# A head loop written out, a copy written as a maximum, and one subtraction moved from VectorE to GpSimd

## The chip, the cores and the metric

The kernel runs on one core of one Trainium2 chip. The metric is the device time of one execution in microseconds (us). The inputs are float32, and the result is compared with a float32 reference, so most products are made from a high and a low half of each operand.

## The reference, cut to what matters

A sequence of 2048 tokens of width 256 goes through four sublayers, each followed by a residual sum and a layer norm.

```
x = layernorm(x + L0_attn(x))   # 16 heads of 128, rotary, causal, softmax
x = layernorm(x + L0_ffn(x))    # ternary weight, tanh ball projection
x = layernorm(x + L1_attn(x))   # 16 query heads, 4 key heads, window of 64
x = layernorm(x + L1_ffn(x))    # 16 experts, top 4, plus a shared expert

q, k, v = x @ wq, x @ wk, x @ wv      # of L0_attn, per head
q, k = rope(q), rope(k)
logits = q @ k.T / sqrt(128), causal
attn = softmax(logits) @ v @ wo, summed over the heads
```

Only the code of the first sublayer, the rotary attention, is changed.

## The kernel before, in words

All of the rotary attention is in `rotary_attention`. One head after another is computed, with all 2048 tokens in on-chip memory. The tokens are cut into 16 query tiles of 128 (index i), 8 pairs of tiles (index j) and, along the keys, blocks of 128. Every float32 operand of a product is held as a high part (type fp32r) and a low part (the rest), and a product is three matmuls: high by high, high by low, low by high.

The steps of one head, with the engine that makes each and the names in the profile:

- `split` (POOL, which is GpSimd): weights `w_raw` into `w_hi` and `w_lo`, once a head; `split_out` likewise for `wo`.
- `project c.x` (PE, which is TensorE; L569): 512 tokens of the queries (x = 0) or the keys (x = 1) into a PSUM bank, 8 times a head.
- `multiply` (DVE, which is VectorE; L758): times cosine into `direct`, times sine into `crossed`.
- `swap` (DMA from the SP queue): the halves of `crossed` change places, into `swapped`.
- `rotate` (POOL, L511): `direct` += `swapped`.
- `upper` (ACT, which is ScalarE; L672): `qk_hi` from `direct`. `lower` (L765, on DVE before): `qk_lo` = `direct` - `qk_hi`. `direct` has two buffers, so `multiply` of a part waits for `lower` of the part two before it.
- `scores i.p` (PE, L596 to L600): query tile i by up to eight key blocks, 24 pieces a head; `maximum` (DVE, L775) and `negate` (L781 to L786) find the row's largest score.
- `exponent` (ACT, L687): `probs`; `halve_high` (ACT, L696) and `halve_low` (POOL, L516) write `probs` as two float16 halves; `turn` (DMA) transposes these into `turned`.
- `widen_high` (ACT, L708) and `widen_low` (DVE, L797): the transposed halves as fp32r, `pT_hi` and `pT_lo`, four key blocks at a time, 20 chunks a head.
- `mix j.g` (PE, L616 to L618): the probabilities times the values, summed in the bank `PV`; `mix_high` (ACT, L717) and `mix_low` (DVE, L803) take it out as `a_hi` and `a_lo`; `mix_low` also adds the two partial sums of a row (L809) and inverts them.
- `out j` (PE, L629 to L631): times `wo`; `accumulate` (DVE, L818) adds it to `Y`, scaled.

Which step an engine takes next is not left to a scheduler. Five tables, `TENSOR_ORDER`, `SCALAR_ORDER`, `VECTOR_ORDER`, `POOL_ORDER` and `QUEUE_ORDER`, list the steps of one turn in the order in which the engine issues them; a plus sign marks a step of the next head, and a number behind a colon the first PSUM bank that the step takes. An engine issues in that order and waits at each step for its inputs, so a step that waits holds back all behind it. The turns of head 0 and of head 15 are written out; those between are a loop on every engine, in which each wait compares a semaphore with a register that is computed in the loop. The DMA queue on SP is written out for all heads.

Of the kernel before, what the change touches and what calls it, by code (L numbers as in the profile page):

```python
# [23 lines left out]
BANK = 512  # L24
# [67 lines left out]
def norm_stage(nc, core, name, nth=0, turns=0, xT_hi=None, xT_lo=None, xT=None, source=None, normalize=True, store=None,  # L92
# [151 lines left out]
    scores11.0:0 values2:5 scores11.1:6 mix3.0 out2:4 values3:5 scores12.0:0 mix3.1 scores12.1:2 scores13.0:4 out3:6  # L244
    mix4.0 scores13.1:0 mix4.1 scores14.0:2 mix4.2 scores14.1:4 project0.1:6+ scores15.0:0 mix5.0 out4:6 scores15.1:2
    mix5.1 project0.0:6+ mix5.2 project1.1:4+ project1.0:5+ out5:6 mix6.0 mix6.1 mix6.2 mix6.3 scores0.0:6+
    scores1.0:4+ scores2.0:3+ scores3.0:5+ out6:0 project2.1:6+ project2.0:4+ mix7.0 project3.1:0+ project3.0:6+
    scores4.0:2+ scores5.0:4+ mix7.1 mix7.2 scores6.0:2+ scores7.0:0+ mix7.3 values0:4+ scores8.0:2+ out7:5 mix0.0+
    scores8.1:6+ scores9.0:0+ values1:4+ scores9.1:6+ mix1.0+ out0:5+ scores10.0:2+ scores10.1:4+ mix2.0+ mix2.1+
    out1:6+"""  # L250
SCALAR_ORDER = """
    exponent10.0 halve_high9.1 mix_high2 exponent10.1 halve_high10.0 values_high2 halve_high10.1 widen_high3.1
    exponent11.0 halve_high11.0 values_high3 widen_high4.0 exponent11.1 mix_high3 widen_high4.1 exponent12.0
    halve_high11.1 widen_high4.2 exponent12.1 halve_high12.0 exponent13.0 halve_high12.1 halve_high13.0 mix_high4
    exponent13.1 widen_high5.0 exponent14.0 exponent14.1 halve_high13.1 widen_high5.1 widen_high5.2 halve_high14.1
    widen_high6.0 exponent15.0 halve_high14.0 upper0.1+ mix_high5 halve_high15.0 widen_high6.1 exponent15.1
    widen_high6.2 upper0.0+ widen_high6.3 halve_high15.1 mix_high6 exponent0.0+ exponent1.0+ halve_high0.0+
    widen_high7.0 halve_high1.0+ exponent2.0+ upper1.1+ exponent3.0+ upper1.0+ halve_high2.0+ halve_high3.0+
    widen_high7.1 widen_high7.2 upper2.1+ exponent4.0+ halve_high4.0+ exponent5.0+ widen_high7.3 halve_high5.0+
# [61 lines left out]
def rotary_attention(nc, core, consts, wqkv, wo, xT_hi, xT_lo, meanwhile):  # L321
# [7 lines left out]
    for steps in (TENSOR, SCALAR, VECTOR, POOL, QUEUE):  # L329
        for sooner in (1, 0):  # L330
            for name, which, ahead in steps:
                if ahead == sooner:
                    place[name, which] = PER[name]
                    PER[name] += 1
# [1593 lines left out]
```

## Time and profile before

| | us |
|---|---|
| three runs, median | 2162.62 |
| three runs, lowest and highest | 2161.67, 2165.07 |
| the profiled execution | 2164.3 |
| its span, first to last instruction | 2162.5 |
| mean granted TensorE clock in the profile | 0.963 |

The span is what the profile's views cover; 1.8 us of the profiled execution lie around it. Busy time of an engine is the time in which one of its instructions ran, without register, branch and semaphore instructions. Matmuls overlap, so a busy PE has some slack inside it. PEld is the weight load of TensorE.

### The profile page before, as it was taken

The page shows a single profiled execution, that of the slowest core. Times are in us where ns is not written, and L with a number is a line of the kernel's source. Part 1 is how long each engine was busy: PE and PEld are TensorE (multiplying, and loading weights), DVE is VectorE, ACT ScalarE, POOL GpSimd, SP SyncE. Part 2 cuts the span into 40 slices and gives each one's busy share as a digit, 9 for nine tenths or more (in the row PEclk, how much of TensorE's full clock was granted, in tenths as well). Part 3 has the DMA queues.
Part 4 walks back from the last instruction along what each step waited for, and adds up shares of the span by engine and source line. Part 5 has one row for each costly group of instructions (what it writes and reads, how often), then busy time and mean ns, then how long its engine had stood idle before and what let it go on. Part 6 is the DMA issues. An engine that isn't in the chain of part 4 may idle for free. (4 is left out here: it accounts for less than half of the span.)

```text
span 2162.5 us, 41004 instructions
## 1 busy us (share of the span) xinstructions
PE 1908.8 (88%) x12784; PEld 1680.5 (78%) x12784; DVE 1705.1 (79%) x3488; ACT 1365.7 (63%) x2756; POOL 1095.3 (51%) x715
## 2 busy tenths in 40 slices
PE   5998999999999999999989999975699999987971
PEld 4887878878788787887877878874599999984751
DVE  3898898998989989898898898976656666666825
ACT  2777777777777677777777777763455656553120
POOL 2666666767666666666666766740223222220061
PEclk8999999999999999999999999996799999998996
DMA  5676666665767666676666675750111120005065
GB/s 123 128 134 125 136 137 125 136 134 117 148 120 138 129 122 135 121 137 136 124 133 127 128 142 115 139 111 8 52 39 33 32 53 18 21 13 180 1 170 145
DMA packets 633315, 230.63 MB, mean 107 GB/s; under 512 B 585275, under 2 KB 605499, under 8 KB 633235
## 3 DMA queue, kind: packets, MB, share of 16 engines
q1 hardware_dynamic: 630163, 225.46, 50.5%
q0 software_dynamic: 3072, 4.20, 1.0%
q8 instruction: 40, 0.66, 0.1%
q14 instruction: 40, 0.33, 0.0%
HBM read 34.80 MB, written 10.49 MB: 21 GB/s over the span
## 5 line engine op out<-in xcount | busy, mean ns | idle before, releaser
L516 POOL TENSOR_TENSOR l_halves<-l_probs,l_halves 128x1024 f16<-128x1024 f32 (+7 forms) x384 | 649.2, 1702 | 390.7 <-ACT l_halves L696 390.7
L797 DVE CAST l_pT_lo<-l_turned 128x1024 fp32r<-128x1024 f16 (+1 forms) x320 | 400.8, 1256 | 15.1 <-PE PV L618 13.6
L616 PE MATMUL PV<-l_pT_hi,l_v_hi 128*128 128x256 f32 (+1 forms) x1152 | 334.2, 290 | 51.3 <-DVE l_pT_lo L797 22.1
L687 ACT ACTIVATE l_probs<-S,l_neg_max 128x1024 f32<-128x1024 f32 (+3 forms) x224 | 224.7, 1003 | 173.8 <-DVE l_neg_max L786 171.4
L617 PE MATMUL PV<-l_pT_lo,l_v_hi 128*128 128x256 f32 (+1 forms) x1152 | 325.8, 283 | 0.0
L618 PE MATMUL PV<-l_pT_hi,l_v_lo 128*128 128x256 f32 (+1 forms) x1152 | 325.1, 282 | 0.0
L696 ACT ACTIVATE l_halves<-l_probs 128x1024 f16<-128x1024 f32 (+7 forms) x384 | 306.6, 803 | 24.9 <-DMA l_turned<-l_halves 22.0
L708 ACT ACTIVATE l_pT_hi<-l_turned 128x1024 fp32r<-128x1024 f16 (+1 forms) x320 | 306.4, 968 | 24.0 <-PE PV L618 20.2
L616 PEld LDWEIGHTS PV<-l_pT_hi,l_v_hi 128*128 128x128 f32 x1152 | 221.1, 192 | 71.9 <-issue 46.4
L775 DVE TENSOR_REDUCE l_part_max<-S 128x1 f32<-128x1024 f32 (+3 forms) x224 | 242.5, 1082 | 20.6 <-PE S L600 14.7
L511 POOL TENSOR_TENSOR l_direct<-l_direct,l_swapped 128x512 f32<-128x512 f32 x128 | 200.6, 1567 | 104.3 <-DMA l_swapped<-l_crossed 104.3
L617 PEld LDWEIGHTS PV<-l_pT_lo,l_v_hi 128*128 128x128 f32 x1152 | 220.8, 192 | 2.2
L618 PEld LDWEIGHTS PV<-l_pT_hi,l_v_lo 128*128 128x128 f32 x1152 | 220.5, 191 | 0.0
L1131 POOL TENSOR_TENSOR l_probs<-l_probs,l_row_inv 128x512 f32<-128x512 f32 x64 | 66.6, 1040 | 301.4 <-DVE l_row_inv L1354 301.4
L596 PE MATMUL S<-l_qk_hi 128*128 128x512 f32 (+3 forms) x432 | 171.7, 397 | 5.5 <-ACT l_probs L687 5.4
L597 PE MATMUL S<-l_qk_lo,l_qk_hi 128*128 128x512 f32 (+3 forms) x432 | 162.8, 377 | 0.0
L598 PE MATMUL S<-l_qk_hi,l_qk_lo 128*128 128x512 f32 (+3 forms) x432 | 162.5, 376 | 0.0
L672 ACT ACTIVATE l_qk_hi<-l_direct 128x512 fp32r<-128x512 f32 x128 | 80.7, 630 | 95.8 <-POOL l_direct L511 93.7
L581 PE MATMUL TP<-l_w_hi,xT_lo 128*128 128x128 f32 x512 | 140.7, 275 | 0.0
L581 PE MATMUL TP<-l_w_lo,xT_hi 128*128 128x128 f32 x512 | 140.7, 275 | 0.0
L1316 ACT ACTIVATE l_probs<-l_masked,l_neg_max 128x128 f32<-128x128 f32 x256 | 99.8, 391 | 64.0 <-DVE l_neg_max L1365 64.0
L581 PE MATMUL TP<-l_w_hi,xT_hi 128*128 128x128 f32 x512 | 138.3, 270 | 0.0
(270 smaller groups left out, 5517.4 us busy)
## 6 DMA issues: line engine op xcount, KB each, us to landing
l_swapped<-l_crossed SPq DMA_DIRECT2D x256, 128.0 KB, 2.4
l_w_raw<-in_wqkv SPq DMA_DIRECT2D x16, 384.0 KB, 4.4
l_turned<-l_halves SPq DMA_TRANSPOSE x384, 4.2
moe_wgu<-in_w_gu SPq DMA_DIRECT2D x16, 352.0 KB
routed<-moe_zeros SPq DMA_DIRECT2D x4, 1024.0 KB, 8.5
moe_y_routed<-routed SPq DMA_DIRECT2D x8, 512.0 KB, 7.4
l_late_hi<-l_v_hi SPq DMA_DIRECT2D x28, 128.0 KB, 2.3
l_late_lo<-l_v_lo SPq DMA_DIRECT2D x28, 128.0 KB, 2.4
```

The lines of the kernel that those rows point to most:

```text
L511: pool.tensor_tensor(direct[:, n % 2, :], direct[:, n % 2, :], swapped[:, n % 2, :], ALU.add).then_inc(rotated, 1)
L516: pool.tensor_tensor(halves[:, n % 3, 0:m, 1, :], probs[:, n % 3, 0:m * P].rearrange("p (n c) -> p n c", c=P), halves[:, n % 3, 0:m, 0, :] ...
L581: last = pe.matmul(out[:, m * P:(m + 1) * P], y[:, k, toks], w[:, k, 2 * HD:QKV], start=(n == 0), stop=(n == len(parts) - 1))
L596: pe.matmul(to, qk_hi[:, 0, q], qk_hi[:, 1, keys], start=True, stop=False)
L616: pe.matmul(PV[:, cols], v_hi[:, k, :], hi, start=(k == 0), stop=False)
L617: pe.matmul(PV[:, cols], v_hi[:, k, :], lo, start=False, stop=False)
L618: last = pe.matmul(PV[:, cols], v_lo[:, k, :], hi, start=False, stop=(k == 2 * j + 1))
L687: act.activation(probs[:, n % 3, 0:piece_blocks(i, p) * P], scores_of(i, p), ACT.Exp, bias=neg_max[:, i:i + 1], scale=SCALE0, accum_out=pa ...
L696: act.activation(halves[:, n % 3, 0:m, 0, :], probs[:, n % 3, 0:m * P].rearrange("p (n c) -> p n c", c=P), ACT.Copy).then_inc(halved_high, 1)
L708: act.activation(pT_hi[:, CHUNKS.index((j, g)) % 2, 0:m, :], turned[:, SHARES.index((j, g // 2)) % 3, start:start + m, 0, :, :].rearrange( ...
L775: dve.tensor_reduce(part_max[:, i, p:p + 1], scores_of(i, p), AX.X, ALU.max).then_inc(part_max_done, 1)
L797: dve.tensor_copy(pT_lo[:, CHUNKS.index((j, g)) % 2, 0:m, :], turned[:, SHARES.index((j, g // 2)) % 3, start:start + m, 1, :, :].rearrange ...
```

## The change

It touches the rotary attention alone.

- `widen_low` makes `pT_lo` by a reduction that takes the maximum over an axis of one element, instead of a copy. The value is the same.
- `lower` is issued by POOL instead of DVE, with the same operands.
- The sum of the two partial row sums is made by two operations on one column each, with the second part as a scalar per partition, instead of one operation that adds two tensors of two columns.
- The loop over the heads is written out on all engines, so every wait is for a constant.
- All five tables have a new order, and the steps that belong to the next head end at another place.

```diff
-                dve.tensor_copy(pT_lo[:, CHUNKS.index((j, g)) % 2, 0:m, :],
-                                turned[:, SHARES.index((j, g // 2)) % 3, start:start + m, 1, :, :].rearrange("p n r c -> p n (r c)")
-                                ).then_inc(pT_lo_done, 1)
+                dve.tensor_reduce(pT_lo[:, CHUNKS.index((j, g)) % 2, 0:m, :],
+                                  turned[:, SHARES.index((j, g // 2)) % 3, start:start + m, 1, :, :].rearrange("p n r c -> p n (r c)").unsqueeze(3),
+                                  AX.X, ALU.max).then_inc(pT_lo_done, 1)
...
-            def lower(head, c, x):
-                cols = slice(c * BANK, (c + 1) * BANK)
-                dve.wait_ge(upper_done, due(head, 0, "upper", c, x))
-                dve.tensor_tensor(qk_lo[:, x, cols], direct[:, PARTS.index((c, x)) % 2, :], qk_hi[:, x, cols].bitcast(F32),
-                                  ALU.subtract).then_inc(lower_done, 1)
...
+            def lower(head, c, x):
+                cols = slice(c * BANK, (c + 1) * BANK)
+                pool.wait_ge(upper_done, due(head, 0, "upper", c, x))
+                pool.tensor_tensor(qk_lo[:, x, cols], direct[:, PARTS.index((c, x)) % 2, :], qk_hi[:, x, cols].bitcast(F32),
+                                  ALU.subtract).then_inc(lower_done, 1)
...
-                    dve.tensor_tensor(row_sum[:, two], part_sum[:, two, 0], part_sum[:, two, 1], ALU.add).then_inc(sum_done, 1)
-                    dve.wait_ge(sum_done, at(head[0], 4, 4 * head[1] + j - 3))
+                    for i in (2 * j, 2 * j + 1):
+                        dve.tensor_scalar(row_sum[:, i:i + 1], part_sum[:, i, 0:1], part_sum[:, i, 1:2], 1.0,
+                                          ALU.add, ALU.mult).then_inc(sum_done, 1)
+                    dve.wait_ge(sum_done, at(head[0], 8, 8 * head[1] + 2 * j - 6))
...
-            turn(-1, (1,))
-            turn(0, (0, 1))
-            with dve.Fori(1, H0 - 1) as h:
-                turn(h, (0, 1))
-            turn(H0 - 1, (0,))
+            for h in range(-1, H0):
+                turn(h, aheads_of(h))
...
-    halve_low5.0+ rotate3.1+ rotate3.0+ halve_low6.0+ halve_low7.0+ split_out+ halve_low8.0+ halve_low8.1+
-    halve_low9.0+"""
+    halve_low7.0 halve_low8.0 halve_low8.1 lower3.0 halve_low9.0 halve_low9.1 halve_low10.0 halve_low10.1 split+
```

DVE, in the part of a turn in which the queries and keys of the next head are made. Before, inside the loop; the names are those of the steps above.

```order
307 L795 REGISTER_ALU
308 L797 CAST l_pT_lo<-l_turned 128x1024
309 L765 TENSOR_TENSOR l_qk_lo<-l_direct,l_qk_hi 128x512
310 L753 REGISTER_ALU
311 L758 TENSOR_TENSOR l_direct<-TP,l_cosT 128x512
312 L758 TENSOR_TENSOR l_crossed<-TP,l_sinT 128x512
313 L765 TENSOR_TENSOR l_qk_lo<-l_direct,l_qk_hi 128x512
314 L753 REGISTER_ALU
315 L758 TENSOR_TENSOR l_direct<-TP,l_cosT 128x512
316 L758 TENSOR_TENSOR l_crossed<-TP,l_sinT 128x512
```

The same part of a turn on DVE in the changed kernel:

```order
346 L793 TENSOR_REDUCE l_pT_lo<-l_turned 128x1024 x2
347 L816 SCALAR_TENSOR_TENSOR Y<-S,l_row_inv,Y 128x256 x2
348 L760 TENSOR_TENSOR l_direct<-TP,l_cosT 128x512
349 L760 TENSOR_TENSOR l_crossed<-TP,l_sinT 128x512
350 L760 TENSOR_TENSOR l_direct<-S,l_cosT 128x512
351 L760 TENSOR_TENSOR l_crossed<-S,l_sinT 128x512
352 L793 TENSOR_REDUCE l_pT_lo<-l_turned 128x1024
353 L771 TENSOR_REDUCE l_part_max<-S 128x1
```

The subtractions into `qk_lo` and the register operations are gone from DVE, and the two multiplies of a part are no longer kept apart by them.

POOL, in the same part of a turn, before:

```order
108 L516 TENSOR_TENSOR l_halves<-l_probs,l_halves 128x3x128
109 L515 REGISTER_ALU
110 L516 TENSOR_TENSOR l_halves<-l_probs,l_halves 128x4x128
111 L510 REGISTER_ALU
112 L511 TENSOR_TENSOR l_direct<-l_direct,l_swapped 128x512
113 L515 REGISTER_ALU
114 L516 TENSOR_TENSOR l_halves<-l_probs,l_halves 128x5x128
115 L511 TENSOR_TENSOR l_direct<-l_direct,l_swapped 128x512
116 L515 REGISTER_ALU
117 L516 TENSOR_TENSOR l_halves<-l_probs,l_halves 128x6x128
```

POOL, in the changed kernel:

```order
341 L525 TENSOR_TENSOR l_halves<-l_probs,l_halves 128x3x128
342 L525 TENSOR_TENSOR l_halves<-l_probs,l_halves 128x4x128
343 L514 TENSOR_TENSOR l_direct<-l_direct,l_swapped 128x512
344 L519 TENSOR_TENSOR l_qk_lo<-l_direct,l_qk_hi 128x512
345 L514 TENSOR_TENSOR l_direct<-l_direct,l_swapped 128x512
346 L525 TENSOR_TENSOR l_halves<-l_probs,l_halves 128x5x128
347 L525 TENSOR_TENSOR l_halves<-l_probs,l_halves 128x6x128
348 L519 TENSOR_TENSOR l_qk_lo<-l_direct,l_qk_hi 128x512
```

The subtractions into `qk_lo` stand between the rotations and the low halves of the probabilities, so a low half can have one more POOL operation ahead of it.

PE, around the output projection `out5` in a turn, before:

```order
1041 L569 MATMUL TP<-xT_hi,l_w_lo 128x512
1042 L622 REGISTER_ALU
1043 L555 REGISTER_ALU
1044 L629 MATMUL TP<-l_wo_hi,l_a_hi 128x256
1045 L630 MATMUL TP<-l_wo_lo,l_a_hi 128x256
1046 L631 MATMUL TP<-l_wo_hi,l_a_lo 128x256
1047 L629 MATMUL TP<-l_wo_hi,l_a_hi 128x256
1048 L630 MATMUL TP<-l_wo_lo,l_a_hi 128x256
1049 L631 MATMUL TP<-l_wo_hi,l_a_lo 128x256
1050 L605 REGISTER_ALU
1051 L616 MATMUL PV<-l_pT_hi,l_v_hi 128x256
```

The same output projection in the changed kernel, which stands between two projections of the next head:

```order
1561 L577 MATMUL TP<-xT_hi,l_w_lo 128x512
1562 L637 MATMUL S<-l_wo_hi,l_a_hi 128x256
1563 L638 MATMUL S<-l_wo_lo,l_a_hi 128x256
1564 L639 MATMUL S<-l_wo_hi,l_a_lo 128x256
1565 L637 MATMUL S<-l_wo_hi,l_a_hi 128x256
1566 L638 MATMUL S<-l_wo_lo,l_a_hi 128x256
1567 L639 MATMUL S<-l_wo_hi,l_a_lo 128x256
1568 L577 MATMUL TP<-xT_hi,l_w_hi 128x512
```

Before, `out5` takes bank 6 of the PSUM, which holds the product of `project0.0` until its multiply is done; in the new table `out5` takes bank 3, which a score piece held. The register operations ahead of the waits are gone.

## Rows read from the trace of the kernel before

**Rows 1.** The page: busy time, and the granted clock and DMA by slices.

```profile
PE 1908.8 (88%) x12784; PEld 1680.5 (78%) x12784; DVE 1705.1 (79%) x3488; ACT 1365.7 (63%) x2756; POOL 1095.3 (51%) x715
...
PEclk8999999999999999999999999996799999998996
```

**Rows 2.** Busy time of each engine by stage: start, end and length, then engines.

```profile
core 0: us, PE busy (x) PEld busy (x) DVE busy (x) ACT busy (x) POOL busy (x), PEclk, DMA share, GB/s
0.00:96.00 96.00, 69.06 (x386) 58.90 (x387) 54.51 (x94) 47.29 (x84) 40.66 (x37) 0.88 0.57 122
96.00:1465.00 1369.00, 1260.80 (x8378) 1114.47 (x8376) 1218.68 (x2025) 1013.17 (x1721) 897.45 (x549) 1.00 0.67 130
1465.00:2163.00 698.00, 578.93 (x4022) 507.13 (x4022) 431.94 (x1370) 305.20 (x952) 157.16 (x130) 0.91 0.22 59
```

**Rows 3.** The same view of 200 to 1400 us, and the weight split there.

```profile
200.00:1400.00 1200.00, 1111.65 (x7394) 981.04 (x7395) 1081.49 (x1799) 893.75 (x1526) 800.06 (x492) 1.00 0.67 131
...
L493 POOL TENSOR_TENSOR l_w_hi<-l_w_raw,l_zero x13: 1465/1469/1476, 270.6 to 1330.1; 128x768 fp32r<-128x768 f32 x13
```

**Rows 4.** What PE waited for, 200 to 1400 us: total us, times, longest.

```profile
PE PV L616 <- DVE l_pT_lo L797: 20.5, 14, 1.5
PE TP L629 <- DVE l_crossed L758: 18.4, 14, 1.3
PE PV L616 <- issue: 13.7, 13, 1.1
PE TP L629 <- DVE l_a_lo L803: 12.0, 14, 0.9
PE TP L629 <- issue: 11.6, 14, 0.9
PE PV L616 <- DVE l_v_lo L770: 6.4, 14, 0.5
```

**Rows 5.** DVE by form, 200 to 1400 us: busy us, mean ns, idle before.

```profile
L797 DVE CAST l_pT_lo<-l_turned 128x1024 fp32r<-128x1024 f16 x218 | 288.1, 1321 | 5.0 <-PE PV L618 5.0
L775 DVE TENSOR_REDUCE l_part_max<-S 128x1 f32<-128x1024 f32 x122 | 148.2, 1215 | 4.6 <-PE S L598 4.2 <-PE S L600 0.4
L765 DVE TENSOR_TENSOR l_qk_lo<-l_direct,l_qk_hi 128x512 fp32r<-128x512 f32 x112 | 106.9, 955 | 16.2 <-ACT l_qk_hi L672 14.1
...
L797 DVE CAST l_pT_lo<-l_turned 128x512 fp32r<-128x512 f16 x55 | 61.3, 1114 | 0.2
...
L783 DVE TENSOR_SCALAR l_row_max<-l_part_max 128x1 f32<-128x1 f32 x106 | 21.9, 206 | 1.9
L809 DVE TENSOR_TENSOR l_row_sum<-l_part_sum 128x2 f32<-128x2 f32 x55 | 21.5, 391 | 0.0
```

**Rows 6.** DVE lines over the whole span: min/median/max ns.

```profile
L765 DVE TENSOR_TENSOR l_qk_lo<-l_direct,l_qk_hi x128: 671/692/2526, 38.6 to 1398.1; 128x512 fp32r<-128x512 f32 x128
...
L758 DVE TENSOR_TENSOR l_direct<-TP,l_cosT x112: 677/692/693, 32.3 to 1386.9; 128x512 f32<-128x512 f32 x112
```

**Rows 7.** Timeline of DVE, then of POOL, 1050 to 1058 us: start, length.

```profile
1051.15 2.19 DVE L797 CAST l_pT_lo<-l_turned 128x1024 fp32r<-128x1024 f16 x1 [0.38 <-PE PV L618]
...
1057.13 0.69 DVE L797 CAST l_pT_lo<-l_turned 128x1024 fp32r<-128x1024 f16 x1
...
1050.65 2.14 POOL L516 TENSOR_TENSOR l_halves<-l_probs,l_halves 128x1024 f16<-128x1024 f32 x1 [1.34 <-ACT l_halves L696]
1055.37 0.68 POOL L516 TENSOR_TENSOR l_halves<-l_probs,l_halves 128x256 f16<-128x256 f32 x1 [2.58 <-ACT l_halves L696]
```

**Rows 8.** POOL: two forms in 200 to 1400 us, then two lines over the span.

```profile
L516 POOL TENSOR_TENSOR l_halves<-l_probs,l_halves 128x1024 f16<-128x1024 f32 x135 | 302.4, 2244 | 133.4 <-ACT l_halves L696 133.4
L511 POOL TENSOR_TENSOR l_direct<-l_direct,l_swapped 128x512 f32<-128x512 f32 x112 | 177.5, 1585 | 74.5 <-DMA l_swapped<-l_crossed 74.5
...
L511 POOL TENSOR_TENSOR l_direct<-l_direct,l_swapped x128: 1259/1719/1851, 36.6 to 1391.3; 128x512 f32<-128x512 f32 x128
L1075 POOL TENSOR_TENSOR l_wkv_lo<-l_wkv_raw,l_wkv_hi x4: 1262/1292/1302, 1516.6 to 1809.1; 128x512 fp32r<-128x512 f32 x4
```

**Rows 9.** Two reductions of the last sublayer with many short groups.

```profile
L1754 DVE TENSOR_REDUCE moe_above<-moe_greater 128x256 f32<-128x4096 bf16 x1 | 4.4, 4408 | 0.0
L1736 DVE TENSOR_REDUCE moe_total<-moe_exps 128x16 f32<-128x256 f32 x1 | 0.4, 420 | 0.5 <-ACT moe_exps L1670 0.5
```

**Rows 10.** Two stretches as long as a turn: written out, and in the loop.

```profile
90.00:178.00 88.00, 82.02 (x552) 72.91 (x551) 78.93 (x135) 66.22 (x113) 59.94 (x37) 1.00 0.70 132
1000.00:1088.00 88.00, 81.67 (x545) 72.04 (x544) 79.06 (x132) 65.42 (x113) 58.60 (x37) 1.00 0.67 131
```

**Rows 11.** Instruction packets by DMA queue in the first of those stretches.

```profile
q8 instruction: 4, 0.07, 0.3%
q14 instruction: 4, 0.03, 0.1%
```

More of the change, by code:

```diff
@@ L243 @@
 TENSOR_ORDER = """
[L244 to L248, printed above, removed]
@@ L275 @@
[L275 to L280 removed]
+    out0:1 mix1.0 scores9.1:4 values2:5 out1:6 mix2.0 mix2.1 scores10.0:0 scores10.1:4 scores11.0:2 out2:5 mix3.0
@@ new lines @@
+    scores11.1:6 values3:5 mix3.1 scores12.0:0 scores12.1:2 scores13.0:5 project0.1:4+ mix4.0 out3:1 scores13.1:2
+    mix4.1 mix4.2 scores14.0:0 scores14.1:5 project0.0:4+ scores15.0:2 mix5.0 out4:4 scores15.1:0 project1.1:5+
+    mix5.1 mix5.2 project1.0:4+ project2.1:6+ out5:3 project2.0:5+ mix6.0 project3.1:2+ mix6.1 mix6.2 mix6.3
+    scores0.0:4+ scores1.0:3+ scores2.0:6+ scores3.0:1+ out6:0 mix7.0 project3.0:4+ values0:3+ mix7.1 scores4.0:0+
+    mix7.2 scores5.0:5+ mix7.3 scores6.0:0+ scores7.0:2+ scores8.0:5+ mix0.0+ out7:1 scores8.1:0+ values1:4+
@@ L531, in turn @@
                         rotate(head, *which)
+                    elif name == "lower":
+                        lower(head, *which)
                     else:
@@ L538, in _ @@
             pool.wait_ge(zeroed, 5)
-            turn(-1, (1,))
-            turn(0, (0, 1))
-            with pool.Fori(1, H0 - 1) as h:
-                turn(h, (0, 1))
-            turn(H0 - 1, (0,))
+            for h in range(-1, H0):
+                turn(h, aheads_of(h))
         @block.tensor
@@ L549, in open_bank @@
                 h = head[0]
-                body = LOOP if not isinstance(h, int) else LAST if h == H0 - 1 else h
+                body = LAST if h == H0 - 1 else min(h, LOOP)
                 for other, of, back in held_by[body, name, which]:
@@ L657, in _ @@
             pe.wait_ge(tables_done, 5)
-            turn(-1, (1,))
-            turn(0, (0, 1))
-            with pe.Fori(1, H0 - 1) as h:
-                turn(h, (0, 1))
-            turn(H0 - 1, (0,))
+            for h in range(-1, H0):
+                turn(h, aheads_of(h))
         @block.scalar
@@ L741, in _ @@
                 act.activation(sinT[rows_of, 3 * BANK:T], PV[rows_of, :], ACT.Copy, scale=sign).then_inc(tables_done, 1)
-            turn(-1, (1,))
-            turn(0, (0, 1))
-            with act.Fori(1, H0 - 1) as h:
-                turn(h, (0, 1))
-            turn(H0 - 1, (0,))
+            for h in range(-1, H0):
+                turn(h, aheads_of(h))
         @block.vector
@@ L828, in turn @@
                         multiply(head, *which)
-                    elif name == "lower":
-                        lower(head, *which)
                     elif name == "values_low":
@@ L848, in _ @@
             dve.tensor_copy(cosT[:, :], S[:, :, :].rearrange("p b c -> p (b c)")).then_inc(tables_done, 1)
-            turn(-1, (1,))
-            turn(0, (0, 1))
-            with dve.Fori(1, H0 - 1) as h:
-                turn(h, (0, 1))
-            turn(H0 - 1, (0,))
+            for h in range(-1, H0):
+                turn(h, aheads_of(h))
 def ball_projection(nc, core, weight, scale, xT_hi, xT_lo, meanwhile):
```

61 lines of the change are left out of this document (31 added, 30 removed).

## Prediction

> **What bounds the kernel now.** I read the page first: PE has the largest share, DVE is next, and the clock line is at full speed through most of the run [rows 1]. Then the stages: the heads fill 96 to 1465 us, and in these 1369 us PE is busy 1260.8 us at a granted clock of 1.00 and DVE 1218.7 [rows 2]. The fill ahead (96 us) and the 698 us behind are left as they are. A turn takes 88.3 us: the weight split of one head follows that of the one before by (1330.1 - 270.6) / 12 [rows 3]. So 200 to 1400 us holds 1200 / 88.3 = 13.6 turns, and a turn has PE busy for 81.8 us, DVE 79.6, ACT 65.8, POOL 58.9 [rows 3].
>
> PE is idle 6.5 us a turn. The waits say for whom [rows 4]: before the probabilities-times-values products for `pT_lo` or `v_lo` of DVE, before the output projection for `crossed` and `a_lo` of DVE. The four DVE rows add to 57.3 us, and the two of "issue" (25.3 us) stand before the same two lines. Nothing but DVE is ever late for long. The reader is to see an engine that is 90% busy, issues strictly in order, and makes a nearly full PE wait some 14 times for each of these rows, once a turn.
>
> Why DVE is so full is the next view. The copy of 128x1024 takes 1321 ns in the mean and that of 128x512 1114 ns, hardly less for half the work; the subtraction into `qk_lo` takes 955 ns [rows 5] with a median of 692 and a longest of 2526, while the multiply of the same size, one input from PSUM, never leaves 677 to 693 [rows 6]. The timeline shows the rule: a copy that starts at 1051.15, inside a POOL operation that ends at 1052.79, takes 2.19 us; one that starts at 1057.13, when POOL does nothing, takes 0.69 [rows 7]. DVE instructions that copy from on-chip memory, or read two tensors from it, stand still until POOL's current operation is over. A maximum over scores in PSUM has 1215 ns in the mean of 122 [rows 5], a fixed length.
>
> **The page that speaks against the change.** VectorE: DVE Perf Modes, section on the perf-mode tier table, of the Trainium skill, says that a copy inside SBUF may run at two or four elements a cycle and a reduction at one only; by it `pT_lo` would cost 1.21 instead of 0.69 us, 0.52 us more for each long chunk. The trace has the 0.69 [rows 7], but the mean of 1321 ns [rows 5] is above 1.21. SBUF — State Buffer, section "Who interferes with whom", of the same skill, says that a DVE instruction in a two-port mode and GpSimd lock each other out and that a reduction on trn2 never does; rows 6 and 7 agree on the lock, and no run here yet shows a reduction out of on-chip memory beside POOL.
>
> **The change part by part, a turn.**
>
> The maximum over one element. No row has it. From the nearest rows: 256 groups of 16 elements, 4096 in all, take 4408 ns, and 16 groups of 16 take 420 [rows 9], so 1.04 ns an element and about 150 ns fixed, and many groups cost nothing beside their elements. I take 1.21 us for 1024 and 0.68 for 512. The 218 and 55 copies of 13.6 turns are 16 and 4 a turn: before 16 x 1.321 + 4 x 1.114 = 25.6 us, after 16 x 1.21 + 4 x 0.68 = 22.1. DVE gains 3.5. The bound above: if a group of one element costs two cycles, 1.04 ns more for each of 18432 elements, 19.2 us a turn. Below: the 0.69 of the free copy, 16 x 0.52 us less than I take. I stay near the reductions.
>
> `lower` on POOL. DVE loses 8 x 0.955 = 7.6 us. POOL gains eight operations like its own of the same shape and types, 1292 ns in the median where DVE does not disturb it [rows 8]: 10.3 us.
>
> The row sums: 391 ns in the mean [rows 5], four a turn, 1.6 us; two operations on one column at 206 ns [rows 5], four times, 1.6 us. Nothing in the sum, but a wait of up to the length of a POOL operation ahead of the reciprocal goes.
>
> DVE then has 79.6 - 3.5 - 7.6 = 68.5 us a turn.
>
> POOL. It loses time too where DVE holds the shared path: rotate has 1585 ns in the mean and 1259 at best, the 1024-wide half 2244 in the mean [rows 8] and 2.14 in the timeline [rows 7]. Eight rotates at 0.3 and ten halves at 0.1 are 3.4 us back. So 58.9 + 10.3 - 3.4 = 65.8 us. ACT stays at 65.8. In a turn of 82 us each of these is about 80% busy, and DVE 84%.
>
> The written-out heads. Head 0 was written out before and the middle heads were not: over equal 88 us PE is busy 82.0 in the one and 81.7 in the other, with 552 and 545 matmuls [rows 10]. The constant waits and the straight code are worth nothing there, and the four instruction packets of q8 that the written-out stretch needs [rows 11] cost nothing either. I take zero. What covers it is that the sequencers run ahead; if each of these fetches stalled PE by 1 us, 4 x 14 = 56 us would be lost, and that end is inside the range.
>
> The new order. On PE `out5` no longer waits for a bank that a multiply on DVE must free. On DVE the multiplies come sooner, since no subtraction stands ahead of them. On POOL a low half can stand behind one more 1.29 us operation; behind it wait the transposing DMA and, later, both widenings. The order itself I cost at nothing, since the list gives no time.
>
> **The sum.** DVE's lateness is what PE waits for, and DVE is given 11.1 us a turn against PE's 6.5 us of idle time, so PE becomes the bound and the gain is cut off by PE's own work. PE idle in the heads is 1369 - 1260.8 = 108.2 us [rows 2]. Its busy time has slack too, as matmuls overlap; PE's weight loads say how much at most: 1200 - 981.0 = 219 us idle [rows 3], of which much is normal. I take 120 us as what could be won and let one sixth of it remain as small waits: 100 us. From the profiled execution's 2164.3 us that gives 2064; the median of the runs is 1.7 us below it, so **2062 us**. A turn should then take about 82 us.
>
> **The rivals.**
>
> - Smaller gain. The new order leaves about half of PE's waits, for exponents or transposes in place of `pT_lo`: for it speaks that ACT already waits on others and the chains through DMA are long; against it, that four rows of DVE head the list [rows 4]. Half of 108 us is won: 2164.3 - 54, about 2110.
> - POOL takes the place of DVE. Eight subtractions ahead of low halves, if half of them come through to PE: 4 x 1.29 = 5.2 us a turn of the 6.5 come back, 1.3 x 15.5 turns are 20 us: about 2142. If seven of eight come through, 9 us a turn, the kernel is slower by 2.5 x 15.5 = 39 us. Against: 20% of POOL is free.
> - Slower, by the maximum alone: at two cycles an element DVE has 68.5 + 19.2 = 87.7 us of work a turn. It was idle for 88.3 - 79.6 = 8.7 us a turn before; with that the turn is 96.4 us, and 8.1 x 15.5 = 126 us are lost: 2290. It decides from where the 3.5 + 7.6 = 11.1 us saved are eaten: 11.1 us / 18432 elements = 0.60 ns, so from 1.64 ns an element. Against it stand the 4408 ns [rows 9].
> - The change does nothing, as PE's waits come from elsewhere: 2162.
>
> **How the numbers follow.** Forecast (2025 to 2090) 0.60; more than that won 0.04; smaller gain (2090 to 2130) 0.16; POOL half on the path 0.06; within 0.2%, which is about what a measurement of this kernel can tell from no change, 0.03; slower by POOL 0.05; slower by the maximum 0.06. Faster by more than 0.2% is then 0.86, the same 0.03, slower 0.11. The range from 2025 to 2145 holds 0.82; it includes the lost fetches (2062 + 56 = 2118), and the cheaper maximum leads to no other time, since PE is the bound.
>
> **What the profile after would show.** `pT_lo` at one length of 1.21 and 0.68 us, whatever POOL does, or at twice that if the third rival holds. `qk_lo` on POOL at 1.29, rotate at 1.29 instead of 1.59. DVE at about 84% of a turn, POOL at 80%, PE near 97 to 98% busy with its waits for DVE nearly gone, and 82 us from one weight split to the next. I am wrong if DVE's fullness was not why PE waited: then DVE is emptier and PE waits as long as before, for other names.

## The result: 35 us faster, a third of the forecast

The changed kernel takes 2127.89 us (median of 4 runs, 2124.39 to 2132.3) against 2163.24 of the kernel before (2161.67 to 2165.07). The ratio is 0.9834, 95% interval 0.9816 to 0.9852. The forecast was 2062, so 35 us were won where 100 were expected. The profiled execution has a span of 2123.6 us.

### The profile after

The page, busy time and instruction packets over the whole run; this answers to [rows 1].

```profile
PE 1906.6 (90%) x12784; PEld 1689.8 (80%) x12784; DVE 1530.3 (72%) x3424; ACT 1359.6 (64%) x2756; POOL 1153.3 (54%) x843
PEclk7999999999999999999999999996799999999996
q8 instruction: 97, 1.59, 0.3%
q14 instruction: 79, 0.64, 0.1%
```

DVE has 175 us less to do than before and PE the same. The kernel before fetched 40 packets on each of q8 and q14 in the whole run.

Busy time from 200 to 1300 us, a stretch that lies in the heads in every kernel of this study (stretch, length, then engines as in [rows 2]; the granted clock stands behind POOL, then the DMA share). First the kernel before, then the changed one:

```profile
200.00:1300.00 1100.00, 1019.20 (x6771) 898.74 (x6771) 991.82 (x1646) 817.47 (x1395) 732.00 (x450) 1.00 0.67 131
```
```profile
200.00:1300.00 1100.00, 1047.21 (x6979) 933.44 (x6977) 870.40 (x1638) 834.46 (x1434) 794.92 (x565) 0.99 0.74 135
```

DVE went from 90% busy to 79%, PE from 93% to 95%; the step foretold 97 to 98%.

The two operations that no row had shown, from 200 to 1300 us (busy us, mean ns, idle before), DVE and then POOL:

```profile
L793 DVE TENSOR_REDUCE l_pT_lo<-l_turned 128x1024 fp32r<-128x1024 f16 x205 | 247.1, 1216 | 106.6 <-DMA l_turned<-l_halves 68.2 <-issue 20.2 <-PE PV L626 18.0
L793 DVE TENSOR_REDUCE l_pT_lo<-l_turned 128x512 fp32r<-128x512 f16 x51 | 34.7, 681 | 1.0 <-PE PV L626 1.0
L519 POOL TENSOR_TENSOR l_qk_lo<-l_direct,l_qk_hi 128x512 fp32r<-128x512 f32 x104 | 133.8, 1292 | 9.6 <-ACT l_qk_hi L677 9.6
L514 POOL TENSOR_TENSOR l_direct<-l_direct,l_swapped 128x512 f32<-128x512 f32 x103 | 133.2, 1293 | 115.5 <-DMA l_swapped<-l_crossed 115.3
```

All four are as forecast: 1.21 and 0.68 us, 1.29, and the rotation at 1.29 where [rows 8] have 1.585. But the first row's idle time is new. DVE now stands 68.2 us for a transposing DMA; before, the same copies waited 5.0 us in all, and for PE [rows 5].

What PE waited for, 200 to 1300 us (total us, times, longest), then what ACT waited for, the last line being that of the kernel before:

```profile
PE S L604 <- ACT l_probs L692: 18.1, 21, 1.8
PE TP L604 <- DVE l_v_lo L766: 11.0, 12, 1.8
PE PV L624 <- ACT l_pT_hi L713: 9.0, 13, 1.3
PE S L637 <- DVE l_a_lo L799: 6.9, 6, 1.7
...
ACT l_halves L701 <- DMA l_turned<-l_halves: 127.4, 106, 3.4
ACT l_halves L696 <- DMA l_turned<-l_halves: 17.9, 13, 2.1
```

Of the rows of [rows 4] those for `pT_lo` and `crossed` are gone, and those for `a_lo` and `v_lo` are left. ACT heads the list, and ACT waits for transposes: 127.4 us, against 17.9 us in the kernel before. What PE now waits for lies on the ring score, exponent, halves, transposing DMA, widening, product.

The turn, from the splits of the weights (count, min/median/max ns, first and last start in us), in the changed kernel:

```profile
L499 POOL TENSOR_TENSOR l_w_lo<-l_w_raw,l_w_hi x12: 1844/1856/1867, 267.4 to 1216.5; 128x768 fp32r<-128x768 f32 x12
```

(1216.5 - 267.4) / 11 is 86.3 us a turn, against 88.3 before and 82 in the forecast. Single turns go from 82 to 90 us, where those of before differ by about 1 us. Something irregular was added to the heads.

### The profile page after: what moved, and what is told of

It is laid out like the page before. It is cut to its first block and busy times, and to the rows that moved or that the text cites. A ratio compares the mean times of both kernels' runs of the same rounds, so it can differ in the third digit from the quotient of the medians.

```text
span 2123.6 us, 37807 instructions
## 1 busy us (share of the span) xinstructions
PE 1906.6 (90%) x12784; PEld 1689.8 (80%) x12784; DVE 1530.3 (72%) x3424; ACT 1359.6 (64%) x2756; POOL 1153.3 (54%) x843
## 5 line engine op out<-in xcount | busy, mean ns | idle before, releaser
L525 POOL TENSOR_TENSOR l_halves<-l_probs,l_halves 128x1024 f16<-128x1024 f32 (+7 forms) x384 | 602.4, 1579 | 227.6 <-ACT l_halves L701 225.3
L793 DVE TENSOR_REDUCE l_pT_lo<-l_turned 128x1024 fp32r<-128x1024 f16 (+1 forms) x320 | 352.1, 1109 | 136.7 <-DMA l_turned<-l_halves 86.6
L624 PE MATMUL PV<-l_pT_hi,l_v_hi 128*128 128x256 f32 (+1 forms) x1152 | 328.5, 285 | 15.2 <-ACT l_pT_hi L713 12.7
L692 ACT ACTIVATE l_probs<-S,l_neg_max 128x1024 f32<-128x1024 f32 (+6 forms) x240 | 222.0, 925 | 56.9 <-POOL l_halves L525 21.2
L514 POOL TENSOR_TENSOR l_direct<-l_direct,l_swapped 128x512 f32<-128x512 f32 x128 | 165.3, 1292 | 162.0 <-DMA l_swapped<-l_crossed 161.9
L771 DVE TENSOR_REDUCE l_part_max<-S 128x1 f32<-128x1024 f32 (+6 forms) x240 | 236.3, 984 | 20.4 <-PE S L608 18.9
L519 POOL TENSOR_TENSOR l_qk_lo<-l_direct,l_qk_hi 128x512 fp32r<-128x512 f32 x128 | 164.6, 1292 | 12.8 <-ACT l_qk_hi L677 12.8
L692 ACT ACTIVATE l_probs<-TP,l_neg_max 128x128 f32<-128x128 f32 (+2 forms) x144 | 108.7, 755 | 26.7 <-DVE l_neg_max L777 18.8
L604 PEld LDWEIGHTS S<-l_qk_hi 128*128 128x128 f32 x432 | 83.0, 192 | 44.5 <-ACT l_probs L692 32.6
L760 DVE TENSOR_TENSOR l_direct<-TP,l_cosT 128x512 f32<-128x512 f32 x112 | 76.9, 686 | 53.2 <-POOL l_qk_lo L519 44.6
```

The lines of the kernel that those rows point to most:

```text
L514: pool.tensor_tensor(direct[:, n % 2, :], direct[:, n % 2, :], swapped[:, n % 2, :], ALU.add).then_inc(rotated, 1)
L519: pool.tensor_tensor(qk_lo[:, x, cols], direct[:, PARTS.index((c, x)) % 2, :], qk_hi[:, x, cols].bitcast(F32), ALU.subtract).then_inc(lowe ...
L525: pool.tensor_tensor(halves[:, n % 3, 0:m, 1, :], probs[:, n % 3, 0:m * P].rearrange("p (n c) -> p n c", c=P), halves[:, n % 3, 0:m, 0, :] ...
L604: pe.matmul(to, qk_hi[:, 0, q], qk_hi[:, 1, keys], start=True, stop=False)
L624: pe.matmul(PV[:, cols], v_hi[:, k, :], hi, start=(k == 0), stop=False)
L692: act.activation(probs[:, n % 3, 0:piece_blocks(i, p) * P], scores_of(i, p), ACT.Exp, bias=neg_max[:, i:i + 1], scale=SCALE0, accum_out=pa ...
```

## The experiments

Ratios are times divided by that of the kernel before, with the 95% interval behind them.

### 1. The loop put back

```diff
-            for h in range(-1, H0):
-                turn(h, aheads_of(h))
+            turn(-1, (1,))
+            turn(0, (0, 1))
+            with pe.Fori(1, H0 - 1) as h:
+                turn(h, (0, 1))
+            turn(H0 - 1, (0,))
```

The same on ACT, DVE and POOL; everything else as in the changed kernel.

> The changed kernel with heads 1 to 14 as a loop again and waits against registers; orders and operations stay changed. Theory 1 (instruction fetch): in the changed kernel 57 + 46 instruction packets fall into 1100 us of heads, against 3 + 10 before, and its transposes land up to 1.5 us apart from head to head where those of before land within 0.1; if the packets are the cause, the loop brings back equal heads, fewer waits for exponents and transposes, no drop of the granted clock, and 2095 to 2110 us. Theory 2 (the order itself): waits come from the chain halves, transpose, halves again as the order now places it, whatever the form; then 2128 within 8 us, and heads as unequal as now. Theory 3 (register waits cost): 2140 or more.

Measured: **2084.31 us** (2078.81 to 2085.91), ratio 0.9634 [0.9611, 0.9656]. That is 44 us faster than the changed kernel, more than expected. Its busy times, the turn and PE's waits, 200 to 1300 us:

```profile
200.00:1300.00 1100.00, 1067.09 (x7202) 955.91 (x7202) 906.63 (x1692) 865.98 (x1480) 825.86 (x583) 1.00 0.71 139
...
L496 POOL TENSOR_TENSOR l_w_hi<-l_w_raw,l_zero x13: 1462/1467/1482, 267.4 to 1260.6; 128x768 fp32r<-128x768 f32 x13
...
PE S L607 <- ACT l_probs L698: 19.0, 14, 1.5
PE TP L607 <- DVE l_v_lo L775: 10.6, 13, 1.3
PE S L640 <- DVE l_a_lo L808: 2.1, 1, 2.1
```

A turn is (1260.6 - 267.4) / 12 = 82.8 us; the first of these twelve takes 83.5 and all others lie within 0.5 us of the mean. PE is 97% busy. This is nearly what the prediction described, so its working for DVE and the turn holds, and the larger part of the loss lies in the one part that it costed at zero.

PE still waits 19.0 us for exponents here, as long as in the changed kernel (18.1), and ACT waits 81.0 us for transposes, so those two rows of the changed kernel are mostly a matter of the new order and do not measure the loss. What the loop takes away of PE's waits are those for `pT_hi` (9.0 us) and most of those for `a_lo` (6.9 + 2.5 us, now 2.1). Cut at the weight splits, over twelve turns, PE is busy 81.9 us of a turn and idle 4.3 in the changed kernel, 80.4 and 2.4 in the loop kernel, and 81.8 and 6.5 before. So 1.9 of the 3.4 us that a written-out turn costs are idle time and 1.5 are longer busy time, of which a lower granted clock, told at the end, has 1.0.

### 2. The loop of the kernel before written out

The opposite edit in the kernel before, with its order and operations.

> The kernel before with all heads written out and constant waits, nothing else. Theory 1 (instruction fetch): heads become unequal and the time is 2170 to 2190 us. Theory 2: 2163 within 5 us, as head 0, which was written out before, took 87.5 us like the others. If register waits cost something: 2130 to 2155.

Measured: 2176.49 us (2175.34 to 2178.4), ratio 1.0066 [1.0049, 1.0082], 14 us slower. Writing the heads out costs in both kernels, but three times as much in the changed one. I read this as DVE's lateness covering part of it before; no run tried that apart.

### 3. The same order with the load one place later

The other candidate for the irregular turns: the load of `w_raw` waits for the split, 28.0 us in twelve turns and 2.9 at most, with a transpose of block 10 behind it.

```diff
-    ... turn10.0 load+ turn10.1 turn11.0 swap0.1+ ...
+    ... turn10.0 turn10.1 load+ turn11.0 swap0.1+ ...
```

> The changed kernel with the load of the next head's weights issued behind turn10.1 instead of ahead of it. In the changed kernel SP stands 28 us in 1100 before this load, until POOL has split the weights, and turn10.1, whose halves are ready, stands behind it 4.5 us. If this place is what holds back the transposes, 1.5 us a head come back, 2100 to 2110 us. If the waits come from the landing times or elsewhere, 2128 within 8 us.

Measured: 2141.8 us (2133.86 to 2144.36), ratio 0.9891 [0.9866, 0.9915]: slower, not faster, and PE's wait for `l_probs` grew to 31.1 us. The same edit in the kernel with loops:

> The changed kernel with its heads in a loop, and the load of w_raw moved behind turn10.1 in the DMA queue, so that the load's wait for the split (2.9 us, once a head) holds no transpose of block 10. With the heads written out the same move cost 14 us. If that was the cost of the place itself (the load, 1.5 us of issue and 384 KB, then lies ahead of turn11.0 which is nearer to its use), it costs here too: 2090 to 2100. If the move only shifted where the code packets meet transposes, it is worth something or nothing in a loop: 2075 to 2086.

Measured: 2108.58 us (2106.51 to 2111.52), ratio 0.9751 [0.9735, 0.9767], 24 us slower than with the load where it was, a little more than the upper end of what was expected. The later place is worse in both forms, so the place of the load is not a fault of the change.

### 4. Which engine's code costs

Two kernels between the changed one and experiment 1: `for h in range(-1, H0)` on PE alone, and on ACT, DVE and POOL alone.

> The changed kernel with TensorE's heads written out and the loop on VectorE, ScalarE and GpSimd. In the changed kernel 78 of 288 transposes had a packet of q8 in flight beside them and landed 1.07 us late in the mean, 40 had one of q14 alone and landed 0.55 late, 170 had none and landed 0.12 late. If packets that meet transposes are the cause, and q8 is TensorE's queue, this keeps 57 q8 packets and loses q14's: most of the 44 us between 2084 and 2128 comes back, 2110 to 2125. If the cost lies in each engine's own fetch and not in the meeting, PE's waits show it as issue time and the sum over the engines is split evenly: 2095.

> The changed kernel with the loop on TensorE alone, the other three written out: only q14's packets of 8 KB stay. By the packets that meet transposes: 2090 to 2105, heads a little unequal. If written-out heads of the other engines were the cause: 2120 to 2130.

Measured: PE alone written out 2131.31 us (2121.49 to 2139.59), ratio 0.9852 [0.9814, 0.9891]; the other three written out 2082.68 us (2078.72 to 2087.69), ratio 0.9619 [0.9603, 0.9635]. All of the cost comes with PE's program. Packets of instructions, 200 to 1300 us (count, MB, share), PE alone and then the others:

```profile
q8 instruction: 57, 0.93, 0.4%
q14 instruction: 8, 0.07, 0.0%
```
```profile
q14 instruction: 48, 0.39, 0.1%
q8 instruction: 3, 0.05, 0.0%
```

So q8 carries PE's code, in 57 packets of 16 KB, about 4.5 a turn; each takes 0.9 to 1.8 us on one DMA engine. The packets of q14 have 8 KB and take 0.3 to 0.7. To see what they meet I took the 288 transposes of twelve heads and set each one's time from issue to landing against the shortest of the same step. With PE alone written out, the 203 that overlap no packet are 0.09 us late in the mean, and the 75 that overlap one of q8 0.98. In the changed kernel it is 0.12 (170) and 1.07 (78), and the 40 that meet q14 alone are 0.55 late. In the loop kernel 277 of the 288 meet nothing. In the changed kernel PE is not stopped by its own fetching in a way that the trace shows: none of its waits stands without a releaser, and in the kernel with PE alone written out, PE is idle for under 0.2% of the time in which a q8 packet is under way (the mean of the stretch is 4.7%), and most idle 5 to 7 us after its start.

### 5. A body of two heads

```diff
-            with pe.Fori(1, H0 - 1) as h:
-                turn(h, (0, 1))
+            with pe.Fori(0, 7) as k:
+                turn(k * 2 + 1, (0, 1))
+                turn(k * 2 + 2, (0, 1))
```

> The changed kernel with its heads in loops, but TensorE's loop goes over seven pairs of heads, two heads written out in its body, all waits on register values as in a loop of single heads. Theory 1, it is the code that has to come (a body of two heads doesn't stay in TensorE's instruction buffer and is fetched at each pass, some 9 packets of 16 KB for two heads as when all heads are written out): 2115 to 2135, with 50 or more q8 packets in the 1,100 us. If a body of two heads still stays on the chip: few q8 packets and 2080 to 2090. Rival: constant waits or the different first turn make TensorE's written-out program slow, whatever is fetched: 2080 to 2090 with 50 packets.

Measured: 2143.15 us (2139.22 to 2147.32), ratio 0.9902 [0.9869, 0.9934], 59 us slower than the loop over single heads, and 8 above the expected range. The packets, the busy times, and PE's row ahead of the output projection with its idle time:

```profile
q8 instruction: 69, 1.13, 0.4%
...
200.00:1300.00 1100.00, 1041.46 (x6866) 928.77 (x6865) 865.08 (x1618) 826.34 (x1413) 787.40 (x560) 0.98 0.72 133
...
L640 PE MATMUL S<-l_wo_hi,l_a_hi 128*128 128x256 f32 x128 | 40.3, 315 | 23.9 <-issue 14.8 <-DVE l_a_lo L809 8.3 <-ACT l_probs L699 0.5
```

All waits are on registers here, as in the single loop, so it is not the constant waits that make PE's written-out program slow: time is lost with register waits too when code has to be fetched. The 59 us are no clean measure of the packets, as two other things are in them. PE's sequencer takes 3.6 to 4.1 us for the branch at the end of each of six passes (0.21 us in the loop over single heads), and PE is idle 1.8 to 2.7 us right behind it, the 14.8 us of the row. This stall is PE's own and exists in this kernel alone. And the granted clock is at the lower level for long enough to lose 24 us of the 1,100, against 2 in the single loop. The Trainium skill says, in Runtime: NRT & Kernel Launch, section "Instruction fetch mechanics", that a branch to code outside the two blocks at hand stops the engine until the target has come, and that straight code is fetched in blocks of 16 KiB at a cost mostly hidden. The trace agrees that such a stall exists (3.6 to 4.1 us) and, for PE, on the block size. It does not agree on the two blocks: the loop over single heads goes back over some 4.5 blocks in 0.21 us, with three packets on q8 in the whole 1,100 us. Nor does it agree on the size for the other engines (8 KB on q14) or on the cost: straight code of PE costs 44 us here.

### 6. Packets without the code

The base is the kernel of experiment 4 with PE in its loop (2082.68). ACT, four times a head, issues a copy from DRAM to DRAM on which nothing waits until the stage ends.

```diff
+            def copy_row(h, n):
+                row = 4 * h + n
+                act.dma_start(extra[row:row + 1, 0:4096], ...).then_inc(extra_done, 16)
...
+                    if (name, which, ahead) in EXTRA and h >= 0:
+                        copy_row(h, EXTRA.index((name, which, ahead)))
```

> The kernel whose TensorE heads are in a loop and whose other heads are written out (2082.7), with four transfers more a head: ScalarE issues four copies of 16 KB from one place in DRAM to another, contiguous, on which nothing waits until the end of the stage. They stand for the instruction packets of TensorE's written-out heads (57 packets of 16 KB in 1,100 us, 4.5 a head), without any change of TensorE's program. Theory 1, the written-out heads cost time because a 16 KB packet occupies a DMA engine for about 1 us and a transpose's share queues behind it: 2105 to 2130, with transposes that meet a packet landing about 1 us later, if the copy goes as one packet; if it is split into sixteen of 1 KB, each delays little and the time is 2083 to 2092. Theory 2, TensorE itself stops while its instructions come and the transposes have no part in it: 2080 to 2090 either way, like the kernel with four tiny copies.

> The control of the kernel with four 16 KB copies a head: the same four instructions of ScalarE at the same places, each moving 64 bytes. What ScalarE's issue of a transfer costs shows here and the bytes' share doesn't. Both theories: 2080 to 2092 (ScalarE is busy about 79% of these 1,100 us and an issue takes little of it). Over 2100 would mean that the issue on ScalarE costs by itself, and only the difference of the two counts.

Measured: 2092.24 us (2085.38 to 2095.58) and 2088.99 us (2087.4 to 2095.63). No difference, but the test missed its aim: the 16 KB went as sixteen packets of 1 KB, 46 ns each in the median, and held no engine for long. So the rows were made wide enough to stay whole, sixteen rows of 16 KB at a pitch of 32 KB:

> The same four extra transfers a head as in the kernel with 16 KB copies (TensorE's heads in a loop, four copies issued by ScalarE, DRAM to DRAM, nothing waits on them). There each copy was cut into sixteen packets of 1 KB of 44 ns, one on each DMA engine, so that nothing queued behind it for long, and the time stayed that of the tiny copies (2092 and 2089). 
Measured: **2111.84 us** (2110.34 to 2112.99), ratio 0.976 [0.9734, 0.9786], 23 us slower than with the tiny copies (0.9673 [0.9655, 0.969]), inside the expected range. There are 52 such copies in the 1,100 us. Half of their 1664 packets have 16 KB and took 0.6 to 1.3 us each, the others have 4 bytes:

```profile
q10 hardware_dynamic: 1664, 13.63, 3.9%
q8 instruction: 3, 0.05, 0.0%
```

This shows that large packets on the DMA engines, four times a turn, make this kernel slower with no change to PE's code. It shows the direction, and with a much larger dose about half of the size: 832 packets of 16 KB, sixteen at a time, against 57 single ones of PE's code. They meet the same seven of the 24 transposes in every turn, where PE's packets wander. The delays fit it: summed over the 24 steps of `turn`, from the end of the low half to the landing, the transposes take 130.5 us a turn with the tiny copies and 133.1 with the large ones, 2.6 more for 23 us; with PE alone written out it is 134.3 against 129.6 with the other three written out, 4.7 more for 49 us, and in the changed kernel 135.9 against 129.0 in its loop kernel, 6.9 more for 44 us. So 6 to 10 us of time for each microsecond a turn. That the packets come through the transposes to PE is therefore shown in direction and argued in size. What stays open is whether all of the 44 us comes this way; the copies also took bandwidth, and they don't fall at the places in the turn where PE's packets fall.

### 7. The operations and the order apart

The copies of before in the loop kernel, and the four `lower` back on DVE in the loop kernel:

> The changed kernel with the loop (2084 us) and the copy in place of the maximum over one element, nothing else. The copy waits for GpSimd's operations, which now fill more of a head: its mean should be 1.3 us or more instead of 1.21, and GpSimd's operations are held up in turn. By the contention theory 2084 + 15.5 x 3 to 6 us = 2130 to 2175. Rival: DVE now has time to spare, the free copy is 0.69, and nothing is lost: 2075 to 2095.

> The changed kernel with its heads in loops and only the four lower back on VectorE, in the new order, one step ahead of the next multiply. What GpSimd's share of the change is worth: by the step of the prediction 7.6 us a head of VectorE's time goes back to it (69.0 to about 76 of 82.7 us) while GpSimd gets 5.2 free. If VectorE is still what TensorE waits for in the loop: 2110 to 2140. If it has room enough by now: 2080 to 2095.

Measured: 2143.03 us (2141.18 to 2147.26), ratio 0.9902 [0.9885, 0.9918], and 2150.99 us (2146.97 to 2157.52), ratio 0.9949 [0.9936, 0.9963]. Taking one of them away costs 59 and 67 us of the 79 that the loop kernel gains, so they aren't terms of a sum: in this order, which was made for both, each is of use only with the other. With the copies, DVE and POOL hold each other up again; behind the two rows stands PE's largest wait there, and last the largest with `lower` on DVE (200 to 1300 us):

```profile
L802 DVE CAST l_pT_lo<-l_turned 128x1024 fp32r<-128x1024 f16 x204 | 287.1, 1418 | 46.6 <-PE PV L629 36.6 <-DMA l_turned<-l_halves 8.4
L514 POOL TENSOR_TENSOR l_direct<-l_direct,l_swapped 128x512 f32<-128x512 f32 x104 | 143.5, 1380 | 84.3 <-DMA l_swapped<-l_crossed 84.2
...
PE PV L627 <- issue: 38.9, 13, 3.0
...
PE TP L586 <- DVE l_qk_lo L755: 40.2, 13, 3.4
```

The profile names no releaser for the first of the two waits, but it stands ahead of the product that needs `pT_lo`, 13 times and each 3.0 us long. At each of the 13 a copy into `pT_lo` that starts 0.1 us behind a POOL operation takes 2.3 us, and PE goes on 0.1 us after its end.

The maximum alone, in the kernel before:

> The kernel before with the maximum over one element in place of the copy, nothing else. By the prediction DVE gains 3.5 us a turn; with order and the other operations as before, 2163 - 15.5 x 3.5 = 2109 us if all of it comes through to PE. Rival: the order was made for the old lengths and PE's waits before the output projection are for multiplies, which stay; then 2135 to 2163. Lengths of 1.21 and 0.68 us for pT_lo in both cases.

Measured: 2162.54 us (2156.37 to 2168.27), ratio 0.9998 [0.9983, 1.0013], nothing. The two forms in it show why:

```profile
L797 DVE TENSOR_REDUCE l_pT_lo<-l_turned 128x1024 fp32r<-128x1024 f16 x200 | 241.9, 1210 | 18.9 <-PE PV L618 18.2 <-DMA l_turned<-l_halves 0.7
L765 DVE TENSOR_TENSOR l_qk_lo<-l_direct,l_qk_hi 128x512 fp32r<-128x512 f32 x103 | 139.8, 1357 | 0.5 <-ACT l_qk_hi L672 0.5
```

A long widening is 0.11 us shorter, 1.8 us a turn for sixteen, and a short one 0.44, 1.8 us for four; each of the eight subtractions, 955 ns in [rows 5], takes 1357, 3.2 us a turn more. The gain and the loss nearly cancel. The wait for POOL has moved from the copies to the subtraction, and in part to the operation that adds the two partial row sums (614 ns against 391). The changed kernel has neither operation of this kind on DVE.

All three changed operations in the loop and order of before, with `lower` one step behind the rotation in POOL's order:

> The kernel before, its loop and its order of all other steps, with the three changed operations: maximum over one element, the subtractions into the low halves on GpSimd (each placed one step behind the rotation of its part), the row sums by two operations. If operations alone give the gain: 2085 to 2110. If the order has to be made for them, as the maximum alone gave 2162.5 in the old order: 2140 to 2165, with TensorE waiting at the same output projections as before.

Measured: 2280.44 us (2278.97 to 2281.64), ratio 1.0538 [1.0521, 1.0556]. PE's first wait there, DVE's, and the busy times with the granted clock:

```profile
PE TP L590 <- POOL l_qk_lo L502: 42.6, 12, 3.6
...
DVE l_direct L752 <- POOL l_qk_lo L502: 125.8, 45, 5.9
...
200.00:1300.00 1100.00, 986.39 (x6226) 868.41 (x6225) 798.89 (x1474) 758.24 (x1287) 711.37 (x502) 0.94 0.63 121
```

The new order with the three operations of before:

> The order of the changed kernel with the three operations of before (copies for pT_lo, the four lower on VectorE again, the row sums by one addition), heads in their loop. The other half of the pair with ops_only (the operations alone: slower, 2280 against 2163). If the operations need the order and the order is worth nothing by itself, this kernel stays near before, 2145 to 2180. If the new order is itself worth most of the gain, it comes near the loop kernel's 2084: 2085 to 2120. If an order worked out for other durations harms the old operations, it is slower than before, over 2180: VectorE then carries 80 us a head again and TensorE waits for pT_lo, a_lo and the crossed copies as before.

Measured: 2257.68 us (2256.17 to 2262.49), ratio 1.0441 [1.0424, 1.0459].

```profile
PE TP L586 <- DVE l_qk_lo L755: 33.1, 11, 3.2
...
200.00:1300.00 1100.00, 992.79 (x6310) 884.68 (x6308) 947.30 (x1534) 760.94 (x1299) 649.74 (x419) 0.95 0.63 122
```

PE waits there 33.1 us for `qk_lo` of DVE in the 1,100 us. Operations alone +117 us, order alone +96, both -79. The granted clock, 1.00 throughout these 1,100 us of the kernel before, has a large share in the two losses: its records sum to 61 and 53 us lost at the lower level, and to 29 us in the kernel with the copies and 15 in that with `lower` on DVE, against 2 in the loop kernel. How much of the slowdowns would be left at the full clock no run shows.

## Why the prediction was wrong, step by step

- **What bounds it: DVE's lateness, with the copies and subtractions held up by POOL.** Right. PE's waits for `pT_lo` and `crossed` went, and bringing the copies back costs 59 us, a part of it by the clock.
- **The maximum at 1.21 and 0.68 us, no lock with POOL.** Right: 1216 and 681 ns in the mean, while POOL's rotations fell to 1293. The rival that makes it two cycles an element is refuted.
- **`lower` on POOL, 1.29 us each.** Right: 1292 ns. DVE has 68.1 us a turn, as forecast (68.5); its share is 79% and not 84% since turns are longer, and 82% in the loop kernel. POOL has 62.2 us a turn and not 65.8, in the changed kernel and in the loop kernel alike, so 72 and 75% and not 80%. What POOL gets back when DVE no longer holds it up was put at 3.4 us and is 6.9: the rotations and long halves gave what was expected, and the shorter halves and the splits of the weights, left out of that term, gave as much again (the half of 384 columns went from 1176 to 925 ns).
- **The written-out heads at zero.** This is the step that failed: they cost 44 us (2127.89 against 2084.31), nearly the 56 us that the text gave as their bound and didn't take. The measured 2128 lies between the stated 2025 and 2145, but the range reaches so far for two other reasons, PE stalled by its fetches (2118) and POOL half on the path (2142). Neither is what happened, so that the range holds the time is luck. Two errors of reading lie in it. The two stretches in [rows 10] had the same 88 us by choice, so they compared PE's busy share and not the length of a turn. And they came from a kernel in which DVE was late anyhow: there the written-out heads cost 14 us, 1 us a turn, and 3 in the changed kernel. The cover that I named, sequencers that run ahead, does hide PE's own fetching, as far as the trace shows. What it doesn't hide is the packet on a DMA engine that a transpose needs: transposes that meet one land 1.0 us late. That this makes up the whole 44 us is not shown.
- **The order at nothing.** Right only together with the operations. Alone the order costs 96 us and the operations 117, so neither can be given a price by itself.
- **The sum.** The loop kernel, which is the change without that step, has 82.8 us a turn where about 82 was forecast, and 2084 us where the sum gave 2062. PE still waits 19.0 us for exponents and 10.6 for `v_lo` in 1,100 us. Of the 120 us taken as what could be won the loop kernel wins 79, so a third stayed and not one sixth; this is the second term that was mis-sized, by 22 us. PE's idle time fell from 6.5 to 2.4 us a turn, and its busy time from 81.8 to 80.4.
- **The rivals.** "Smaller gain" had the time (2110 forecast, 2128 measured, its range 2090 to 2130) but half of the mechanism: exponents do head PE's list in place of `pT_lo`, and do so with the loop too, but with the same order and the loop PE's idle time falls to 2.4 us a turn, and the rest of the loss came with PE's code. "POOL takes the place of DVE" does not come with the new order; in the old order it does, at +117 us, three times its price.

The granted clock has a share in the 44 us. In the changed kernel it falls in heads where before it never did: of four stretches of 20 us that hold a fall this is one, followed by the next 20 us.

```profile
760.00:780.00 20.00, 18.81 (x118) 17.57 (x117) 13.56 (x28) 15.20 (x28) 10.62 (x8) 0.83 0.65 122
780.00:800.00 20.00, 19.06 (x121) 16.68 (x121) 17.21 (x28) 14.18 (x24) 14.99 (x10) 1.00 0.75 135
```

0.83 over 20 us is 6.8 us at the lower of the two levels, 1.2 GHz, and 3.4 us lost. Summed over the 1,100 us the changed kernel loses 12 us so, the loop kernel 2, the kernel before none. Each of the four falls begins at most 2.0 us after PE went on from a wait of 1.2 to 1.8 us; I read them as following from the delays, which no run tried apart.

## What to carry to other kernels

Price code that has to be fetched by whom its packets meet, not by whether the engine that fetches stops: look up how long such a packet holds a DMA engine and what small latency-bound transfers share it. In this kernel it paid to keep in a loop the engine with the most instructions, with a body of one head and not two, and it cost nothing to write out the others. When you take the slack out of the engine that everything waited for, costs that its lateness had covered can come to light, so evidence from the kernel before that something "costs nothing" has to be read where that slack is absent. Two edits that remove the two sides of one conflict have no separate prices: test both alone and both together. The best versions here are the changed kernel with all loops (2084.31) and the one with PE in a loop alone (2082.68), which can't be told apart.

## What the hardware showed that I had not expected

- A 16 KB instruction packet takes 0.9 to 1.8 us on one DMA engine, and a transposing DMA that meets one lands 1.0 us late in the mean, where some 4.2 us from issue to landing are usual.
- PE's branch back costs 0.21 us in a loop of one head and 3.6 to 4.1 us in a loop of two. One head is about 4.5 packets of code and stays with PE; two heads, about nine, are fetched again at each pass (69 packets in 1,100 us), so the limit lies between.
- A contiguous copy of 16 KB between two places in DRAM goes as sixteen packets of 1 KB, and costs the kernel nothing (2092.24 against 2088.99).
- A reduction over an axis of one element reads 128x1024 fp16 in 1216 ns, with a smallest and largest of 1197 and 1222 beside POOL, where the copy has 0.69 us free and 1.32 in the mean. The Trainium skill says in SBUF — State Buffer, section "Who interferes with whom", that a reduction never contends with GpSimd on trn2; the trace agrees. The free copy of [rows 7] starts at 1057.13 and a long POOL operation 0.02 us behind it, so a copy that starts first keeps its 0.69 us.
